# Graph attention, a step of the loop: scores before value products, first exponentials and logits before the split of the output

### What is the reference?

```python
q = (x @ Wq.T).reshape(B, N, NUM_HEADS, HEAD)
k = (x @ Wk.T).reshape(B, N, NUM_HEADS, HEAD)
v = (x @ Wv.T + bv).reshape(B, N, NUM_HEADS, HEAD)
a = jnp.einsum('bnhd,bmhd->bhnm', q, k) * SCALE + encoding_bias[:, None, :, :]
pad_mask = jnp.all(a == 0, axis=-1)
a = jnp.where(pad_mask[..., None], -jnp.inf, a)
a = jnp.nan_to_num(jax.nn.softmax(a, axis=-1))
o = jnp.einsum('bhnm,bmhd->bnhd', a, v).reshape(B, N, HIDDEN)
return _layernorm(x + o @ Wo.T + bo)
```

### What does the change do?

In every step, TensorE makes the scores first and then the value products. VectorE takes the logits ahead of `low_oT`, and ScalarE the first exponentials ahead of `round_oT`. The row scale of a step's last unit goes from the end of its step to the start of the next one, behind the wait for the next scores. `scores` gets a wait for the copies of the transposed probabilities that were in its banks, which the value products ahead of it had waited for until now.

```diff
 # ScalarE
                 for s in range(STEPS):
                     w = chunk_of(g, s - 2, prev, cur)
+                    if cur:
+                        exp_unit(g, GB * s, prev)
                     if w and s < 2:
                         round_oT(*w, first=False)
                     if cur:
-                        exp_unit(g, GB * s, prev)
                         if s == 0:
                             copy_qk(g, 2)
                         exp_unit(g, GB * s + 1, prev)
 # VectorE
                 for s in range(STEPS):
                     if cur:
                         logits_waits(g, s)
+                        if s:
+                            scale_of_rows(g, GB * s - 1)
+                        elif prev:
+                            scale_of_rows(g - 1, UNITS - 1)
+                    if prev and cur and s == 2:
+                        residual(g - 1, 0, ps_proj[OUT_BANK[0]])
+                    if cur:
+                        for j in range(GB):
+                            minus_logits(g, GB * s + j)
                     w = chunk_of(g, s - 2, prev, cur)
                     if w and s < 2:
                         low_oT(*w)
-                    if prev and cur and s == 2:
-                        residual(g - 1, 0, ps_proj[OUT_BANK[0]])
-                    if cur:
-                        for j in range(GB):
-                            minus_logits(g, GB * s + j)
...
-                    if cur:
-                        scale_of_rows(g, GB * s + 3)
+                    if cur and not nxt and s == STEPS - 1:
+                        scale_of_rows(g, UNITS - 1)
 # TensorE
             def scores(g, c, prev):
                 pe.wait_ge(qk_copied, at(g, 2 * NC, 2 * c + 1))
+                if c == STEPS - 1:
+                    pe.wait_ge(probs_T_done, at(g, UNITS, GB - 1))
+                elif prev:
+                    pe.wait_ge(probs_T_done, at(g - 1, UNITS, GB * (c + 2) - 1))
                 if c or prev:
                     pe.wait_ge(logits_done, at(g, UNITS, GB * c - 1))
...
                 for s in range(STEPS):
+                    if cur:
+                        scores(g, s, prev)
                     if w := chunk_of(g, s - 2, prev, cur):
                         values(*w, very_first=w[0] is g and not prev and w[1] == 0)
                     if cur:
-                        scores(g, s, prev)
                         first_half(g, s, prev2, prev)
```

More of the change, by code:

```diff
@@ L459, in body @@
                         logits_waits(g, s)
-                    w = chunk_of(g, s - 2, prev, cur)
-                    if w and s < 2:
-                        low_oT(*w)
+                        if s:
+                            scale_of_rows(g, GB * s - 1)
+                        elif prev:
+                            scale_of_rows(g - 1, UNITS - 1)
                     if prev and cur and s == 2:
@@ L467, in body @@
                             minus_logits(g, GB * s + j)
+                    w = chunk_of(g, s - 2, prev, cur)
+                    if w and s < 2:
+                        low_oT(*w)
                     if cur and s == 1:
```

### What does the profiler show before the change?

How to read it: one execution, slowest core, us unless ns; L and a number is a source line. 1 busy time by engine, 2 the same in 40 slices (tenths; PEclk the granted TensorE clock), 3 DMA queues, 4 the chain that set the end, 5 groups by cost and what they waited for, 6 DMA issues and landing times.

```text
span 650.6 us, 19007 instructions
## 1 busy us (share of the span) xinstructions
PE 608.5 (94%) x5856; PEld 530.3 (82%) x5856; DVE 530.8 (82%) x2555; ACT 470.9 (72%) x1874; POOL 366.3 (56%) x390
## 2 busy tenths in 40 slices
PE   5969999999999999999999999999999999999982
PEld 3757889889888887988888788988978888898882
DVE  5865798878978887897888879788897988789786
ACT  2768688777877877688687858877786787768770
POOL 2265473664737467473755747366574746647342
PEclk9969999999999999999999999999999999999997
DMA  7210031220313113031310403121031311301112
GB/s 267 81 49 18 3 114 51 79 83 0 113 48 113 48 32 129 0 113 48 113 48 3 147 11 113 48 97 64 0 113 48 113 48 41 120 0 50 49 50 97
DMA packets 29862, 44.97 MB, mean 69 GB/s; under 512 B 1168, under 2 KB 27536, under 8 KB 29840
## 3 DMA queue, kind: packets, MB, share of 16 engines
q1 hardware_dynamic: 29840, 44.70, 19.9%
HBM read 32.11 MB, written 12.58 MB: 69 GB/s over the span
## 4 chain that ended last, share of the span: by engine, by line
PE 80%; ACT 7%; DVE 7%; issue 4%; DMA 2%; POOL 0%; ACTq 0%; POOLq 0%; DVEq 0%
PE ps_proj L531 30%; PE ps_proj L540 12%; PE ps_proj L550 11%; PE ps_scores L572 10%; PE ps_scores L563 8%; PE ps_oT L584 7%; ACT probs L277 3%; ACT probs_T L293 3%; DVE neg_logits L373 1%; DVE v L405 1%; DMA w_raw<-in_wvT 1%; DVE y L435 1%; DVE abs_max L381 1%; DMA w_raw<-in_wkT 1%; DMA out<-y 1%
## 5 line engine op out<-in xcount | busy, mean ns | idle before, releaser
L277 ACT ACTIVATE probs<-neg_logits,neg_max 128x128 f32<-128x128 f32 x768 | 299.9, 402 | 133.7 <-DVE neg_max L373 133.7
L233 POOL TENSOR_TENSOR probs<-probs,row_scale 128x512 f32<-128x512 f32 x192 | 202.1, 1053 | 263.2 <-DVE row_scale L391 260.2
L373 DVE CUSTOM_DVE_ANT_0 neg_logits<-ps_scores,neg_adj 128x128 f32<-128x128 f32 x768 | 165.5, 286 | 2.2 <-PE ps_scores L563 2.1
L277 ACT ACTIVATION_READ_ACCUMULATOR probs<-neg_logits,neg_max 128x1 f32 x768 | 152.7, 199 | 0.0
L381 DVE TENSOR_REDUCE abs_max<-neg_logits 128x4 f32<-128x512 f32 x192 | 130.3, 678 | 0.0
L293 ACT COPY probs_T<-ps_scores 128x512 f32<-128x512 f32 x192 | 98.7, 599 | 10.5 <-PE ps_scores L572 10.4
L572 PE MATMUL ps_scores<-ident,probs 128*128 128x128 f32 x768 | 94.6, 277 | 5.4 <-DVE neg_max L373 3.6
L572 PEld LDWEIGHTS ps_scores<-ident,probs 128*128 128x128 f32 x768 | 86.9, 143 | 13.7 <-issue 6.9
L387 DVE RECIPROCAL inv_sum<-exp_sum 128x4 f32<-128x4 f32 x192 | 32.7, 170 | 43.8 <-ACT probs L277 43.4
L550 PE MATMUL ps_proj<-wo_hi,oT_hi 128*128 128x384 f32 x189 | 65.6, 347 | 2.8 <-DVE oT_lo L396 2.8
L584 PE MATMUL ps_oT<-probs_T,v 128*32 128x128 f32 x1536 | 52.0, 276 | 14.6 <-DVE v L405 13.2
(11 more groups left out here) (59 smaller groups left out, 1026.0 us busy)
## 6 DMA issues: line engine op xcount, KB each, us to landing
x_rows<-in_x SPq DMA_DIRECT2D x16, 768.0 KB, 4.5
xT_raw<-in_xT SPq DMA_DIRECT2D x15, 768.0 KB, 5.5
out<-y SPq DMA_DIRECT2D x15, 768.0 KB, 3.6
adj_raw<-in_adj SPq DMA_DIRECT2D x16, 256.0 KB, 3.6
xT_raw<-in_xT SPq DMA_DIRECT2D x3, 256.0 KB, 4.3
out<-y SPq DMA_DIRECT2D x2, 384.0 KB, 2.5
w_raw<-in_wkT SPq DMA_DIRECT2D x1, 576.0 KB, 4.0
w_raw<-in_wqT SPq DMA_DIRECT2D x1, 576.0 KB, 6.4
```

The lines of the kernel that those rows point to most:

```text
L233: nc.gpsimd.tensor_tensor(e, e, row_scale[:, u % E_RING].unsqueeze(2).to_broadcast([P, HC, N]), ALU.mult).then_inc(probs_scaled, 1)
L277: last = nc.scalar.activation(probs[:, r, h], neg_logits[:, u % A_RING, h], ACT.Exp, scale=-1.0, bias=neg_max[:, r, h:h + 1], accum_out=ex ...
L373: last = nc.vector.tensor_tensor_reduce(out=neg_logits[:, u % A_RING, h], in0=ps_scores[h][:, b * N:(b + 1) * N], in1=neg_adj[:, b], scale ...
```

### How fast was the old version?

| | before |
|---|---|
| time, median of 3 runs | 651.85 us |
| time of the profiled execution | 652.67 us |
| span in its profile | 650.6 us |
| mean granted TensorE clock | 0.986 of full speed |
| TensorE matmuls (PE) | 608.5 us busy, 94% |
| VectorE (DVE) | 530.8 us, 82% |
| ScalarE (ACT) | 470.9 us, 72% |
| GpSimd (POOL) | 366.3 us, 56% |
| chain that ended last | PE 80%, ACT 7%, DVE 7%, issue 4%, DMA 2% |

### What happened to the run time?

The edit saved 0.79% of the run time.

The changed kernel takes 647.16 us (median of 6 runs, 646.86 to 648.01) against 652.33 us for the kernel before (median of 6 runs, 651.08 to 653.01): ratio 0.9921, 95% interval 0.9909 to 0.9933. That is 5.2 us less. The profiled execution has a span of 645.4 us against 650.6.

What follows compares the result with a forecast made beforehand. TensorE, 94% busy, was taken to bound the kernel. Terms of -13.2 (v wait), +11 (q wait) and -1.5 (logits) summed to about -3.7 us, giving 648.2 us, between 644.5 and 652.5.

Steps and rivals of the forecast that it cites:

- -13.2 for v: Step 2: TensorE's idle time for the last v copy, 0.83 us in each of 16 groups, goes, covered by 1.10 us of scores.
- +11 for q: Step 0: scores wait for ScalarE's uncovered q copy, 0.7 us in fifteen more groups, 10.5 us, up to 12.
- -1.5 for the logits: Logits move ahead about 2 us in steps 0 and 1, 1 us in step 2; gain 1 to 2 us.
- late ScalarE: Step 0: q copy starts half a microsecond late, 15 groups lose 1.2 us each, kernel takes 655; slower given 0.09.
- The later split has some 2 us of room: The output's later split has some 2 us before the projections that read it; the last row scale has room too.

### Why was the prediction right, and where its terms were off?

I forecast 648.2 us (644.5 to 652.5), as an exchange of two holes on TensorE with a small gain left over; the kernel took 647.16 us against 652.33. The direction, the size and the exchange held. The sum was -13.2 for v, +11 for q and -1.5 for the logits; the traces give -13.4 for v and +13.0 for q, which leaves about -4.8 us for all the rest. So two terms were too small, one on each side, by 2.0 and by about 3.3 us, and they largely cancelled: that the forecast came within 1.0 us of the measured time is in part luck.

The main cause of the outcome: the order of TensorE moved a wait instead of removing it, and 3.6 of the 5.2 us come without it, from the orders of the other two engines. The wait of the value products for v fell from 14.6 to 1.2 us, the wait of the scores for q rose from 0.7 to 13.7 us. Making the value products first in step 0 alone, with all else as changed, removed the q wait and took 633.81 us; with only the orders of VectorE and ScalarE changed the kernel took 648.29 us, 3.6 us under the kernel before, with its v wait as it was, and TensorE's order on top of that gave 1.1 more. In the repeated groups VectorE's order, logits ahead of the low half, is all of the gain: with it alone a group takes 38.29 us, as with both orders, against 38.52, because the transposes of step 0, which need those logits, no longer start late (0.28 us of each step 0). The row scale moved together with the logits and was not told apart from them. By one repeated group, each step from its first product to the first of the next step, in us from the chains (a step's sum holds its waits, and the q wait falls at the end of step 2):

| kernel | step 2 | step 0 | step 1 | group |
|---|---|---|---|---|
| before | 13.03 | 12.73 | 12.76 | 38.52 |
| changed | 13.90 | 12.53 | 11.92 | 38.35 |
| TensorE's order alone | 13.91 | 13.22 | 12.13 | 39.26 |
| VectorE's and ScalarE's orders alone | 13.09 | 12.44 | 12.76 | 38.29 |
| VectorE's order alone | 13.09 | 12.45 | 12.75 | 38.29 |
| changed, values first in step 0 | 13.02 | 12.46 | 11.92 | 37.40 |

- "The 13.2 us of v wait go": right. The forecast was that 1.10 us of scores cover the hole of 0.83 us; step 1 fell by 0.84 us a group, and v was ready at 306.40 us, 0.4 before the scores ended (306.80), as forecast. The first group kept 1.2 of its 2.3 us, and 1.4 us that the profile had booked as issue ahead of the same products went too, 13.4 in all.
- "Step 0 gets a q hole of 0.7 us in 15 more groups, 10.5 to 12 us": right in mechanism, too small; it cost 13.0 us. The 0.7 us is what the groups outside the loop pay. In the 13 groups of the loop it was 0.89, and the 0.19 more lies between the end of the copy and the first scores: 15 x 0.7 + 13 x 0.19 = 13.0. It was not a late ScalarE, which the forecast had named as the danger: the copy began at 318.78 us, behind the last exponential, where the projection had ended at about 318.71, so ScalarE was late by 0.07 us at most.
- "TensorE seldom waits for the logits; 1 to 2 us, chiefly around the first group": this is the term that was mis-sized. VectorE's order alone earned 2.8 us, both orders 3.6, chiefly in the repeated groups. The list of waits had a single wait for the logits, 3.6 us in the first group, and I took that for all. But the transposes of step 0 began at 328.54 us, 0.13 us after the last logits (they ended at 328.41), and took 1.96 us of the chain where the same 16 take 1.75 elsewhere. With 0.08 us of issue that is 0.29 us a group, and 14 such groups make 4.1 us. It is a late start more than a slow run: with the logits early the transposes began 0.16 us before the projection ahead of them had ended; before the change they began 0.08 us after it. The run with VectorE's order alone saved 12.73 - 12.45 = 0.28 in step 0; its step 2 took 0.06 more, so a group fell by 0.23. (The changed kernel keeps 0.20 of step 0, since the first scores after its q wait take 1.17 us of the chain instead of 1.10.) The logits also moved ahead by less than the 2 us (steps 0 and 1) and 1 us (step 2) that I counted: against the first product of their step by 1.3, 1.4 and 0.4 us.
- "The later split has some 2 us of room": right, with more to spare. The low half of the last chunk ended at 337.66 us, and the output projection that reads it began at 342.30; TensorE's listed waits for a low half are 2.1 us after and 2.8 before.

Where the 5.2 us lie: the first group ends 1.5 us earlier (the projections after it begin at 53.20 instead of 54.68 us), the second loses its v wait and so 0.8 more; the fourteen groups behind that make 2.2, some 0.16 each; and 0.7 fall in the last group, where VectorE's next work on the chain follows the scores and begins 1.56 us into the step instead of 2.25 (613.80 behind 612.31, and 618.99 behind 616.74). The 1.5 us of the first group are not TensorE's order: they are there in full with only the orders of VectorE and ScalarE changed (53.19), and absent with VectorE's alone (54.73). The granted clock of the first group differs between these traces too, so order and clock are not told apart there. A difference of clock between executions does not make the 5.2 us, though: the executions on record with a mean granted clock of 0.993 took 651.3 to 651.9 us before and 646.9 to 647.0 after.

The parts don't add up: +9.5 us for TensorE's order alone, -3.6 for the others alone, -5.2 for all. With scores first but the split still ahead of the logits, VectorE waits for values, high half and low half before it begins them, and TensorE waited 10.9 us for logits in place of 3.6. So the orders of VectorE and ScalarE together are what makes the scores-first order bearable; which of the two was not tried apart.

Of TensorE's utilization the Trainium skill says (Trainium Kernel Development and Optimization, Performance Expectations) that matmul busy time is a bad metric for how close a kernel is to roofline, the most that it could reach. No run here shows the roofline; the traces agree so far as the share hardly tells the kernels apart: 94% before, 94% after, 93% in the run of 661.43 us and 96% in the run of 633.81.

### What carries over to other kernels?

When the first work of a step is exchanged with the second, ask of each step what the work that used to stand first was covering: here 1.01 us of value products hid a copy of q in step 0, and 1.10 us of scores would hide a late v in step 2, so each step wants its own order. A list of waits shows waits, not late starts: compare what the same run of matmuls takes of the chain from step to step (1.96 against 1.75 us), and whether it begins before or after the end of the run ahead of it, to find holes that no list has. And price a wait from an instance like the one it will have: the one outside the loop cost 0.7 us, those in the loop 0.89.

### What did the runs show of the hardware that was not expected?

A wait at the start of the loop's body cost TensorE more than the same wait outside the loop. In the chain of the kernel after, the last group, outside the loop, goes from the q copy to the scores in 0.04 us, where the loop's groups take 0.23 (319.37).

```profile
587.25 0.58 ACT q_sb L287
587.82 0.04 issue
587.87 1.17 PE ps_scores L572 x32
```

Whether the loop's branch or the further waits of the scores, which compare with a register there, take the 0.19 us was not tried. A branch alone leaves no gap where nothing is waited for: with values first in step 0 the products begin the loop's body at 312.07 us, and the projection ahead of them ends there (307.87 + 4.19). The Trainium skill (Perfetto Trace Analysis, Per-instruction lifecycle) says that a semaphore's way to the other engines is not in the profiler's bars; the trace agrees so far as such time stands under "issue", 0.04 us outside the loop, but no run here shows how the 0.23 divides.

In the first group the traces before and after differ in TensorE's clock as well. A window of the kernel before (us, its length, then busy us and instructions of PE, PEld, DVE, ACT and POOL, then the granted clock, the DMA share and GB/s), with the scores that come after the value products behind the v wait:

```profile
39.00:40.90 1.90, 1.85 (x32) 1.55 (x32) 0.00 (x0) 0.00 (x0) 1.90 (x2) 0.50 0.03 9
```

The same view of the kernel after, for the value products and for the wait for the logits:

```profile
37.50:38.50 1.00, 1.00 (x32) 0.79 (x32) 0.97 (x5) 0.00 (x0) 0.00 (x0) 1.00 0.00 0
38.50:42.00 3.50, 0.06 (x4) 0.00 (x0) 3.50 (x34) 2.50 (x13) 3.30 (x3) 0.69 0.02 5
```

Before, TensorE idled 2.3 us for v, and behind that the granted clock fell to 0.50, the lower of its two levels (1.2 of 2.4 GHz); the scores took 2.09 us at it. After, the scores stand ahead of the wait and took 1.17 us, the wait is 1.2 us, and the clock is still full in the value products behind it; it falls in the wait for the logits. The transposes behind that wait run at 0.50 in both kernels, 3.67 and 3.68 us against 1.91 to 1.96 in later groups.

That the order of TensorE does this is not shown. With only the orders of VectorE and ScalarE changed, the value products stand behind the same wait, and yet the scores behind them took 1.17 us, at a granted clock of 1.00 (38.5 to 39.7 us):

```profile
37.44 1.08 PE L589 MATMUL ps_oT<-probs_T,v 128*32 128x128 f32 x32 [2.34 <-DVE v L406]
38.45 1.17 PE L568 MATMUL ps_scores<-k_sb,q_sb 32*128 32x128 f32 x32
```

So the same wait was followed by the lower level in one trace and by full clock in another. Executions of one kernel differ as well: of seven of the kernel before, the three with a mean granted clock of 0.993 took 651.3 to 651.9 us, and the three at 0.985 to 0.990 took 653.0 to 653.2.
